# Moving the evacuation of a summed tile by one step, and the sum of the next tile behind two scores

### What is the reference?

```python
def step(h, xs_t):                        # 2304 positions, 4 directions, 192 channels, 16 states
    d_t, u_t, B_t, C_t = xs_t
    dA = jnp.exp(d_t[..., None] * A)
    h = h * dA + (d_t * u_t)[..., None] * B_t[:, :, None, :]
    y = jnp.einsum('bkdn,bkn->bkd', h, C_t)
    return (h, y)
...
x = x + _L0_conv_ref(_gn(x), ...)         # with the scan
x = x + _L1_conv_ref(_gn(x), ...)         # softmax attention over 2304 positions, 8 heads
```

### What was edited?

VectorE evacuates a summed tile in the step with `t % SPT == 1` instead of `t % SPT == 0` (SPT is 3), ahead of that step's product. TensorE's first two parts of the next tile's sum, which stood around the first score of the step with `t % SPT == 2`, now stand together behind the second score of that step; the last two parts stay where they were.

```diff
--- before.py
+++ after.py
@@ -1523,18 +1523,17 @@
                 att, att_first = ab is not None, first and kk == 0
                 for t in range(BODY):
                     if scan:
-                        mult_b(kidx, kk, q, t, first)
-                        if kk == 2 and t == 2 * SPT:
+                        if kk == 2 and t == 2 * SPT + 1:
 
                             dve.wait_ge(y_stored[q], b * 512 + 256)
-                        if t % SPT == 0 and not (first and kk == 0 and t < 2 * SPT):
+                        if t % SPT == 1 and not (first and kk == 0 and t < 2 * SPT):
                             T = t // SPT - 2
                             if first and T < 0:
 
                                 y_evacuate(kidx - 1, NS - 1, T + 2 * TG, (kk - 1) % 2)
                             else:
-                                y_evacuate(kidx, q, T, kk % 2,
-                                           ab if kk == 0 and first and t == 2 * SPT else None)
+                                y_evacuate(kidx, q, T, kk % 2, ab if kk == 0 and first and T == 0 else None)
+                        mult_b(kidx, kk, q, t, first)
                     if att and not att_first:
                         leftover(ab * STRETCHES + kk * NS + q, t)
                     if scan and inside and kk * NS + q < FRONT:
@@ -1950,7 +1949,7 @@
                         pe.wait_ge(st_loaded[1], (kidx * NS + q + 1) * 16)
                     if scan:
                         broadcast_u(kidx, kk, q, t, first)
-                    if scan and t % SPT != 1:
+                    if scan and t % SPT == 0:
                         sum_part(t, 0)
                     if prev and t == DEN_MM:
                         free(("den", 0))
@@ -1962,10 +1961,13 @@
                         next_job(JOB_START.index(t))
                     for p in now[0:1]:
                         score(p)
-                    if scan and t % SPT != 1:
+                    if scan and t % SPT == 0:
                         sum_part(t, 1)
                     for p in now[1:2]:
                         score(p)
+                    if scan and t % SPT == 2:
+                        sum_part(t, 0)
+                        sum_part(t, 1)
                     if att and t == 0 and prev:
                         values(prev_hg, f - 1, MB - 1, False)
 
```

### What does the profiler show before the change?

One profiled execution on the slowest core, in us unless ns is written; L12 is line 12 of the kernel. 1 busy time (PEld: TensorE's weight loads), 2 busy tenths in 40 slices (PEclk: granted clock), 3 DMA queues, 4 the chain that ended last, 5 costly groups with the idle time before them and its releaser, 6 DMA issues.

```text
span 9740.8 us, 176695 instructions
## 1 busy us (share of the span) xinstructions
PE 7944.9 (82%) x54736; PEld 2565.6 (26%) x54736; DVE 7310.0 (75%) x6576; ACT 6412.8 (66%) x11830; POOL 6059.2 (62%) x4450
## 2 busy tenths in 40 slices
PE   5687679898798977888688987989878894988668
PEld 2222222222222232222222222222222221222222
DVE  1899759896599947998488965999669895999620
ACT  2344358784687836886477855878468783877478
POOL 0788538883588825887278853888358782887310
PEclk7565579997898978988789977989789895999789
DMA  2566436663466625666166643666346652665310
GB/s 81 187 199 209 142 103 192 203 198 93 145 199 205 189 64 186 197 198 186 60 189 202 197 140 102 198 205 197 91 155 197 197 182 87 195 203 185 93 28 21
DMA packets 767150, 1534.78 MB, mean 158 GB/s; under 512 B 85304, under 2 KB 411428, under 8 KB 757232
## 3 DMA queue, kind: packets, MB, share of 16 engines
q1 hardware_dynamic: 761584, 1520.71, 49.1%
q10 hardware_dynamic: 4608, 2.36, 0.1%
HBM read 1270.29 MB, written 252.44 MB: 156 GB/s over the span
## 4 chain that ended last, share of the span: by engine, by line
PE 36%; DVE 21%; issue 19%; ACT 8%; DMA 7%; POOL 4%; SPq 4%; ACTq 1%; DVEq 0%; POOLq 0%
PE ps L1924 6%; DVE rings L1500 6%; PE ps L1856 6%; DVE ps L1479 5%; PE ps L1844 5%; DVE job_buf L1500 5%; PE ps L1790 5%; ACT probs_buf L1273 3%; PE ps L1831 2%; DMA job_u<-u_scratch 2%; POOL hc_buf L1038 2%; PE ps L2042 1%; PE ps L2041 1%; DMA st_buf<-delta_scratch 1%; PE ps L2072 1%
## 5 line engine op out<-in xcount | busy, mean ns | idle before, releaser
L1273 ACT ACTIVATE probs_buf<-ps 128x384 f32<-128x384 f32 x6912 | 3113.3, 490 | 851.1 <-PE ps L1924 796.0
L1038 POOL TENSOR_TENSOR hc_buf<-rings,rep 128x768 f32<-128x768 f32 x1152 | 2092.5, 1816 | 1067.6 <-DVE rings L1500 856.6
L1924 PE MATMUL ps<-qp_buf,kp_buf 108*128 108x384 bf16 x6912 | 2217.3, 348 | 547.4 <-ACT probs_buf L1273 220.5
L1038 POOL TENSOR_TENSOR hc_buf<-job_buf,rep 128x768 f32<-128x768 f32 x1152 | 2092.4, 1816 | 773.2 <-DVE job_buf L1500 769.9
L1479 DVE TENSOR_TENSOR ps<-ps,rep 128x768 f32<-128x768 f32 x2304 | 2174.7, 944 | 270.5 <-PE ps L1832 268.3
L1856 PE MATMUL ps<-probs_buf,v_buf 128*13 128x384 f32 x13824 | 1573.5, 530 | 27.3 <-ACT probs_buf L1273 16.6
L1844 PE MATMUL ps<-hc_buf,sum_states 128*32 128x144 f32 x24576 | 1538.4, 335 | 43.5 <-DVE y_acc L1510 33.5
L1500 DVE TENSOR_TENSOR_SCAN job_buf<-rings,ps 128x768 f32<-128x768 f32 x768 | 1368.1, 1781 | 65.3 <-ACT rings L1260 12.1
L1831 PE MATMUL ps<-st_buf,pick_channel 96*128 96x512 bf16 x2304 | 1001.8, 435 | 476.3 <-DVE rings L1500 174.0
L1924 PEld LDWEIGHTS ps<-qp_buf,kp_buf 108*128 108x128 bf16 x6912 | 631.5, 97 | 2757.9 <-ACT probs_buf L1273 1885.4
L1260 ACT ACTIVATE st_buf<-st_buf,a_cols 128x768 f32<-128x768 f32 x1152 | 1069.3, 930 | 212.3 <-DMA st_buf<-delta_scratch 211.5
(11 more groups left out here) (196 smaller groups left out, 8098.1 us busy)
## 6 DMA issues: line engine op xcount, KB each, us to landing
st_buf<-delta_scratch SPq DMA_DIRECT2D x1152, 384.0 KB
rings<-delta_scratch SPq DMA_DIRECT2D x1152, 384.0 KB
part_scratch<-job_buf SPq DMA_DIRECT2D x1152, 72.0 KB, 3.8
st_buf<-part_scratch SPq DMA_DIRECT2D x192, 432.0 KB, 7.0
rep<-xd_scratch SPq DMA_DIRECT2D x192, 384.0 KB
job_u<-u_scratch SPq DMA_DIRECT2D x192, 192.0 KB
delta_scratch<-job_buf SPq DMA_DIRECT2D x192, 192.0 KB, 6.3
qp_buf<-qk_scratch SPq DMA_DIRECT2D x864, 36.0 KB
```

The source lines that it names most:

```text
L1038: pool.tensor_tensor(hc[tile % 2][:, chunk(kk, v)], h_ring[t % 2], rep_third(1, kk, v), ALU.mult).then_inc(s["hc_ready"], 1)
L1273: act.activation(probs[(m % 2) * HG + h], bank(slots["score", p]), ACT.Exp, scale=SCALE)\
L1924: pe.matmul(bank(slots["score", p]), k_parts[:, h, m * 128:(m + 1) * 128], q_ring[:, (kk * NS + q) % 2, h, :], start=True, stop=True).then ...
```

### How fast was the old version?

| | |
|---|---|
| time, median of 3 (lowest, highest) | 9754.21 us (9732.62, 9758.53) |
| span of the profiled execution | 9740.8 us |
| busy TensorE, VectorE, ScalarE, GpSimd (share of the span) | 82%, 75%, 66%, 62% |
| 3100 to 3200 us (scan and attention): busy TensorE, VectorE, ScalarE, GpSimd | 92.42, 94.02, 83.03, 87.23 us |
| granted TensorE clock in 3100 to 3200 us | 0.91 of full speed |

### Faster or slower?

Run time went up by 0.52%.

The changed kernel took 9796.11 us (median; 9782.94 to 9811.03), against 9743.42 us for the kernel before in the same comparison. The ratio is 1.0052, with a 95% interval of 1.0034 to 1.0071: slower by about half a per cent, 53 us. The prediction had 9850 us, slower by 1%.

The account below looks back on a forecast made before the run. The prediction took VectorE to set the pace in most of the time, with TensorE close behind. It summed 9754 + 135 - 40 to about 9850 us, between 9770 and 9930, with 0.78 on slower by over 0.3%.

Parts of the forecast that it names:

- The evacuation costs nothing where it stands, and would cost its distance to the next instruction ahead of the product: VectorE: free between product and scan; between a scan and the next product each adds 0.22 us, 768 adding 169 us.
- One in five of this is absorbed where TensorE is late, which leaves 135 us: VectorE's added evacuation time: one in five of the 169 us absorbed where TensorE is late, leaving about +135 us.
- The waits for the sum end, and most of them come back as waits for the broadcast, leaving 40 us: VectorE: 189.6 us in 139 waits removed, most returning as broadcast waits; 0.3 us won each, 40 us.
- TensorE's new order counted as zero: TensorE: later sums hide less of its waits for ScalarE and give scores earlier; zero counted for both.
- its base, 9754 us: The whole kernel's time before the change, 9754 us, to which the prediction added its terms.

### Why the prediction had the direction right and the size too large

The main cause of the slower kernel is the place of the evacuation within its step. Between a product and the scan that reads it VectorE idles, and an evacuation of 0.30 us fits into that gap for nothing: from product to scan it is 1.07 us with the evacuation and 1.08 us without. Ahead of the product it adds 0.20 us to every tile. With the evacuation one step later but behind the product the kernel took 9714.3 us; ahead of the product, as in the change, 9796.1 us. These 82 us outweigh the 35 us by which the first of the two is faster than the kernel before. The change of VectorE's order alone, with TensorE's order as before, took 9795.8 us, the time of the whole change.

Point by point:

- **The evacuation costs nothing where it stands, and would cost its distance to the next instruction ahead of the product**: right. The prediction read 0.22 us from the trace before and had 169 us for 768 evacuations; the trace after shows 0.20 us and 154 us. Less the one in five, that is 12 us of the miss. The 0.22 us were read behind a product, and the evacuation now stands behind a scan.
- **One in five of this is absorbed where TensorE is late, which leaves 135 us: this step failed.** 82 us were paid. The two kernels that give this number differ by about 138 us of VectorE's time, because behind the product the evacuation shares its gap with another copy in 77 steps and costs 0.21 us there. So about four tenths were absorbed by the medians, and a little over half in the profiled executions, where the scans of the eight images took 61 us more (6861.2 and 6922.1 us). It is no property of the first addition: a second copy of the sum at the same place, 161 us of VectorE's time, raised the ratio to the kernel before from 1.0052 to 1.0127, or by about 73 to 87 us, again about half. What absorbs it can be read in VectorE's waits for the broadcast. They were 419.8 us with the evacuation in the gap, 328.0 us with it ahead of the product, and 255.7 us with the second copy. The one-in-five was a guess that rested on no row. It did not use the 204 waits for the broadcast that were there before, with 268.3 us, nor those that the prediction's own next step has come back.
- **The waits for the sum end, and most of them come back as waits for the broadcast, leaving 40 us**: right in the mechanism. The 189.6 us fell to 20.6 us when the evacuation was one step later and in the gap, and the waits for the broadcast grew by 151.5 us. That leaves 17 us, and the agreement of the measured 35 us (10 to 51 us by the interval) with the forecast 40 us is in part luck. The 35 us hold TensorE's new order, which brought 15 us with the evacuation where it was before. They hold about 16 us of loss in the 77 shared gaps, and a loss of 8 us in the scans of the first image, where TensorE waited 25 us for late evacuations, a wait that the prediction did not have. And in the profiled executions the scans of all images were only 9 us shorter; 19 of the 28 us lay outside of them, for a reason that was not looked for. The prediction's reason, that TensorE issues the next broadcast behind the sum, the scores and the values, fits the waits but was not tried by itself.
- **TensorE's new order counted as zero**: near enough. Alone it made the kernel 0.2% faster (9734.7 against 9749.5 us, ratio 0.9982, interval 0.9972 to 0.9993), and beside the late evacuation nothing (9795.8 us without it, 9796.1 us with it). Why the small gain disappears there was not tried.

The prediction had 135 less 40, and 11 us more from its base, 9754 us instead of 9743 us. In its place stand 82 us for the place less 35 us for the delay, 47 us. This difference is no check of the two terms: both were measured against the same kernel, with the evacuation behind the product, which drops out, and the 6 us to the measured 53 us are the two measured times of the kernel before (9749.5 and 9743.4 us).

What is left open is how much of the absorbed time is the broadcast alone. Moving the evacuation from behind the product to ahead of it also lets TensorE start its next sum earlier: inside the scans TensorE waited 39 us for evacuations with the evacuation behind the product, and not at all with it ahead. With the second copy it did not wait for them inside the scans either, so that run shows the share without this.

VectorE's waits for TensorE in four kernels (us; "behind" and "ahead" are of the product):

| kernel | for the sum | for the broadcast | ratio to before |
|---|---|---|---|
| before | 189.6 | 268.3 | 1 |
| late, behind the product | 20.6 | 419.8 | 0.9969 |
| late, ahead of the product (the change) | 37.4 | 328.0 | 1.0052 |
| the change and a second copy | 37.0 | 255.7 | 1.0127 |

### What carries over to other kernels?

A small independent instruction may stand for nothing in the gap between two dependent ones, and its price shows only when it is moved out: look at the distance from start to start with and without it, not at its duration. The gap holds only so much: here an evacuation of 0.30 us was free in it, and cost 0.21 us where a copy of 0.55 us already stood there. Where two engines are nearly in balance, treat the terms as one account: a wait that ends on one semaphore comes back on the next one from the same engine (here nine tenths of it), and time added to one engine is paid only in part (here about half), since the other is late anyhow in many steps. So the waits for the other engine that are in the trace, and those that the change makes, belong in the estimate of the absorbed part; how to size it from them was not tried here.

### What did the runs show of the hardware?

A VectorE instruction that does not depend on the one before it began before that one had ended, and a dependent one did not. Behind the product (0.94 us) the evacuation started after 0.85 us; the scan that reads the product, with nothing between them, started after 1.08 us, or 0.14 us after the product's end. So at this place the dependence costs 0.23 us, as long as an evacuation takes from its start to the scan's (0.22 to 0.23 us). That it is the dependence, with the semaphore that the scan waits for, is read from these rows: no run put a scan that reads something else behind a product.

The Trainium skill's page "VectorE: DVE Perf Modes", section "The DRAIN you can't avoid", says that the next operation does not start until the pipeline has emptied, but that one that is not held starts earlier, and that in its measurement of eight copies the semaphores between them cost nothing extra. The trace agrees that the next operation can start earlier: 0.85 us after the start of a product of 0.94 us. For the scan, which waits for the product's semaphore and reads its result, it shows 1.08 us.

The same evacuation lasted 0.28 us right behind a scan and 0.30 us right behind a product, and the product behind it grew from 0.94 to 0.95 or 0.96 us. It is not the place ahead of the product that shortens it: of the two copies in a row there, the first, behind the scan, lasted 0.28 us, and the second 0.30 us.
